# Normalising and turning x head by head instead of all at once, with weight chunks in the order of their use

## The diff under test

Each head now loads, normalises and turns only its own 171 rows of x (two tiles, 128 and 43 rows). Those of head h + 1 are handled inside head h: statistics after tile 4, normalisation after tile 5, transposes and conversion around tile 6. The reciprocal root comes from a power on GpSimd and one Newton step on VectorE instead of ScalarE's Sqrt. A weight chunk's index now runs over the row half of W first, groups are ordered by halves of the classes, and group pairs wait for two chunks each; the chunk of GpSimd is 7 instead of 2. Groups 12 and 13 hold three and four tiles instead of four and three, and ScalarE converts group 12 before the exponential of tile 0. The load of xp (x again, for the residual) stands behind those of the first tiles of adj. The memsets of the pads go from VectorE to GpSimd.

```diff
-PG = [(0, 4), (4, 3), (7, T - 7)]
+PG = [(0, 3), (3, 4), (7, T - 7)]
+HR = N // 8 + 2
+HROWS = ((0, P), (1, HR - P))
...
-        POOL_CHUNK = 2
+        POOL_CHUNK = 7
...
+        xT_ps = ps[:, 2, 0:DT * HR].rearrange("p (f n) -> p f n", f=DT)
...
@@ SyncE
+            def rows_in(h):
+
+                if h > 0:
+                    sp.wait_ge(s["xT_done"], h)
+                r0 = N // 8 * h
+                for t, k in HROWS:
+                    sp.dma_start(xh[0:k, t, :], x[r0 + t * P:r0 + t * P + k, :]).then_inc(s["x_loaded"], 16)
+
+            rows_in(0)
             for c in range(12):
-                w, ft, half = (Wk, Wq, Wv)[c // 4], c // 2 % 2, c % 2
+                w, ft, half = (Wk, Wq, Wv)[c // 4], c % 2, c // 2 % 2
...
                 if k == 2:
+                    rows_in(1)
+                    sp.dma_start(acc[:, 0:T - 1, :], xp[0:(T - 1) * P, :].rearrange("(t p) d -> p t d", p=P)).then_inc(s["xp_loaded"], 16)
...
                     turn(h, t)
+                    if t == 8 and h < H - 2:
+                        rows_in(h + 2)
...
@@ GpSimd
+            def rows_guess(h):
+
+                pool.wait_ge(s["xvar_done"], h + 1)
+                gp.tensor_tensor(xrstd[:], xvar[:], minus_half[:], ALU.pow).then_inc(s["guess_done"], 1)
...
             for t in range(T):
                 pool.wait_ge(s["masks_scaled"], t + 1)
                 gp.tensor_tensor(bias[:, t, :], bias[:, t, :], masked[t % 2], ALU.add).then_inc(s["masks_ready"], 1)
+                if t == 6:
+                    rows_guess(1)
...
@@ ScalarE
+            def rows_hi(h):
+
+                act.wait_ge(s["xT_done"], h + 1)
+                copy(xnT[:, 0, :, 0:HR], xT_ps, S_X).then_inc(s["xT_hi"], 1)
...
                 for k in range(8):
-                    if k == 4 and first:
-                        weights_hi(range(8, 12))
                     group(h, k)
+                    if k % 2 == 1 and first:
+                        weights_hi(range(k + 3, k + 5))
...
+                group(h, 12)
                 probs(h, 0)
-                for k in range(12, GROUPS):
+                for k in range(13, GROUPS):
                     group(h, k)
...
+                    if t == 6 and not last:
+                        rows_hi(h + 1)
...
@@ VectorE
+            def rows_scale(h):
+
+                dve.wait_ge(s["x_loaded"], 32 * (h + 1))
+                for t, k in HROWS:
+                    V.bn_stats(xstats[0:k, t, :], xh[0:k, t, :]).then_inc(s["stats_done"], 1)
...
+                dve.wait_ge(s["xvar_done"], h + 1)
+                dve.wait_ge(s["guess_done"], h + 1)
+                V.tensor_tensor(xhalf[:], xrstd[:], xrstd[:], ALU.mult).then_inc(s["square_done"], 1)
...
+            def rows_normal(h):
+
+                dve.wait_ge(s["rstd_done"], h + 1)
+                for t, k in HROWS:
+                    V.tensor_scalar(xh[0:k, t, :], xh[0:k, t, :], xmeanvar[0:k, t, 0:1], xrstd[0:k, t:t + 1], ALU.subtract, ALU.mult
+                                    ).then_inc(s["xn_ready"], 1)
+
+            def rows_lo(h):
+
+                dve.wait_ge(s["xT_hi"], h + 1)
+                V.scalar_tensor_tensor(xnT[:, 1, :, 0:HR], xT_ps, S_X, xnT[:, 0, :, 0:HR], ALU.mult, ALU.subtract).then_inc(s["xT_lo"], 1)
...
+                    if t == 4 and not last:
+                        rows_scale(h + 1)
+                    if t == 5 and not last:
+                        rows_normal(h + 1)
                     if t >= LAG:
                         gather_rows(h, t - LAG)
...
+                    if t == 6 and not last:
+                        rows_lo(h + 1)
...
@@ TensorE
+            def rows_turned(h):
+
+                for t, k in HROWS:
+                    pe.wait_ge(s["xn_ready"], 2 * h + t + 1)
+                    for ft in range(DT):
+                        last = M.transpose(xT_ps[:, ft, t * P:t * P + k], xh[0:k, t, ft * P:(ft + 1) * P], ident[0:k, 0:k])
+                last.then_inc(s["xT_done"], 1)
...
-                if first and k % 4 == 0:
-                    pe.wait_ge(s["w_lo"], k + 3)
-                    pe.wait_ge(s["w_lo_pool"], 1)
+                if k == 0:
+                    pe.wait_ge(s["xT_lo"], h + 1)
+                if first and k % 2 == 0:
+                    pe.wait_ge(s["w_lo"], k + 2 - (POOL_CHUNK < k + 2))
+                    if POOL_CHUNK // 2 == k // 2:
+                        pe.wait_ge(s["w_lo_pool"], 1)
...
                     pe.wait_ge(s["logits_done"], T * h + t - 1)
+                    if t == 8 and h < H - 1:
+                        pe.wait_ge(s["xT_lo"], h + 2)
...
                     if t >= LAG:
                         attend(h, t - LAG)
+                    if t == 6 and h < H - 1:
+                        pe.wait_ge(s["logits_done"], T * h + 7)
+                        rows_turned(h + 1)
```

More of the change, by code:

```diff
@@ L44 @@
 QW = NP
+HR = N // 8 + 2
+HROWS = ((0, P), (1, HR - P))
+XW = 176
 CH = [(0, 512), (512, 512), (1024, N - 1024)]
-PG = [(0, 4), (4, 3), (7, T - 7)]
+PG = [(0, 3), (3, 4), (7, T - 7)]
 XR, YR = 4, 4
@@ L88, in sem @@
             return ctx.enter_context(nc.semaphore(name))
-        ARENA = 198528 // 2
+        ARENA = 195328 // 2
         arena = sb("arena", [P, ARENA], F16)
@@ L107, in build @@
         norm = sb("norm", [P, 1], F32)
+        xstats = sb("xstats", [P, 2, 6], F32)
+        xmeanvar = sb("xmeanvar", [P, 2, 2], F32)
+        xvar = sb("xvar", [P, 2], F32)
+        xrstd = sb("xrstd", [P, 2], F32)
+        xhalf = sb("xhalf", [P, 2], F32)
+        minus_half = sb("minus_half", [P, 2], F32)
         stats = sb("stats", [P, T, 6], F32)
@@ L116, in build @@
         wk_s, wq_s, wv_s = wqkv
-        xnT = m.take(2 * DT * NP, F16).rearrange("p (s f n) -> p s f n", s=2, f=DT)
+        xnT = m.take(2 * DT * XW, F16).rearrange("p (s f n) -> p s f n", s=2, f=DT)
+        xh = m.take(2 * D, F32).rearrange("p (t d) -> p t d", d=D)
         kT = m.take(2 * DT * QW, F16).rearrange("p (s f n) -> p s f n", s=2, f=DT)
-        at_q = m.at
         qT = m.take(2 * DT * QW, F16).rearrange("p (s f n) -> p s f n", s=2, f=DT)
-        m2 = Map(arena)
-        m2.at = at_q
-        xn = m2.take(T * D, F32).rearrange("p (t d) -> p t d", d=D)
         v_or_probT = m.take(2 * DT * QW, F16)
@@ L231, in build @@
         token_ps, gate_ps = ps[:, 4, 0:BLOCKS], ps[:, 5, 0:BLOCKS]
-        names = """consts_ready x_tail_zero xp_loaded x_loaded0 x_loaded b1_loaded stats_done meanvar_done var_done std_done rstd_done
+        names = """consts_ready x_tail_zero xp_loaded x_loaded b1_loaded stats_done meanvar_done xmean_set half_set xvar_done guess_done square_done part_done half_done rstd_done
             xn_ready xT_done xT_hi xT_lo b1_done b1_ready w_hi w_lo w_scaled w_lo_pool
@@ L266, in class_out @@
         def class_out(k, j):
-            first = CLASS_N[4 * (k % 2) + 2 * (j // 2)]
+            half = k // 2 % 2
+            first = CLASS_N[4 * half + 2 * (j // 2)]
             at = first * (j % 2)
-            return ps[:, PAIR[k] + j // 2, at:at + CLASS_N[4 * (k % 2) + j]]
+            return ps[:, PAIR[k] + j // 2, at:at + CLASS_N[4 * half + j]]
         def group_io(k, part):
@@ L277, in group_io @@
             buf, q = (kT, qT, vT)[k // 4], k % 4
-            half = q % 2
+            half = q // 2
             n = CLASS_N[4 * half] + CLASS_N[4 * half + 1]
             at = HALF_AT[half]
-            dst = buf[:, part, q // 2, at:at + 2 * n].rearrange("p (b n) -> p b n", b=2)
+            dst = buf[:, part, q % 2, at:at + 2 * n].rearrange("p (b n) -> p b n", b=2)
             return dst, ps[:, PAIR[k]:PAIR[k] + 2, 0:n], S_Q / (S_X * S_W)
@@ L311, in _ @@
         def _(sp):
[L313 to L317, removed]
+            def rows_in(h):
[5 more added lines that the diff above has]
+            rows_in(0)
             for c in range(12):
-                w, ft, half = (Wk, Wq, Wv)[c // 4], c // 2 % 2, c % 2
+                w, ft, half = (Wk, Wq, Wv)[c // 4], c % 2, c // 2 % 2
                 sp.dma_start(w_in[c], w[ft * P:(ft + 1) * P, half * 1024:(half + 1) * 1024]).then_inc(w_loaded[c], 16)
+                if c == 3:
+                    sp.dma_start(b1rows, b1.rearrange("e (f p) -> (e f) p", p=P)).then_inc(s["b1_loaded"], 16)
             def wout(h):
@@ L420, in _ @@
             gp.memset(zero[:], 0.0).then_inc(s["consts_ready"], 1)
+            def rows_guess(h):
+                pool.wait_ge(s["xvar_done"], h + 1)
+                gp.tensor_tensor(xrstd[:], xvar[:], minus_half[:], ALU.pow).then_inc(s["guess_done"], 1)
+            gp.memset(minus_half[:], -0.5).then_inc(s["half_set"], 1)
+            pool.wait_ge(s["half_set"], 1)
             gp.memset(prow[:, :, N:NP], 0.0).then_inc(s["prob_pad"], 1)
+            gp.memset(qT[:, :, :, N:QW], 0.0).then_inc(s["pads_ready"], 1)
+            gp.memset(vT[:, :, :, N:QW], 0.0).then_inc(s["pads_ready"], 1)
+            rows_guess(0)
             pool.wait_ge(s["consts_ready"], 5)
@@ L428, in _ @@
```

(138 more changed lines are left out.)

12 lines of the change are left out of this document (4 added, 8 removed).

## What the kernel has to compute

```python
def _layernorm(x, axis=-1, eps=1e-05):
    m = jnp.mean(x, axis=axis, keepdims=True)
    v = jnp.var(x, axis=axis, keepdims=True)
    return (x - m) / jnp.sqrt(v + eps)

# _L0_gnn_ref(x, adj, adj, Wq, Wk, Wv, Wout); Wq, Wk, Wv: 256 x 2048
q = (x @ Wq).reshape(h, n, d)      # no transpose: head h holds
k = (x @ Wk).reshape(h, n, d)      # the products of 1/8 of the rows of x
v = (x @ Wv).reshape(h, n, d)
a = jnp.einsum('hnd,hmd->hnm', q, k) * scale
a = a + spatial_encoding + edge_encoding
mask = spatial_encoding == 0.0
a = jnp.where(mask, -1000000.0, a)
a = jax.nn.softmax(a, axis=-1)
a = jnp.where(mask, 0.0, a)
out = jnp.einsum('hnm,hmd->hnd', a, v)
out = out.transpose(1, 0, 2).reshape(n, h * d)
return out @ Wout

x = x + _L0_gnn_ref(_layernorm(x, axis=-1), adj, adj, Wq, Wk, Wv, Wout)
x = x + _L0_ffn_ref(_layernorm(x, axis=-1)[None], Wg, bg, W1, b1, W2, b2)[0]
```

## Where the time went without the edit

| | us |
|---|---|
| median of 3 runs | 1137.56 |
| the profiled execution's own time | 1139.91 |
| its span | 1138.3 |
| PE busy | 1037.3 (91%) |
| DVE busy | 686.3 (60%) |
| ACT busy | 457.8 (40%) |
| POOL busy | 351.2 (31%) |

### One profiled run, no edit

How to read it: one execution, slowest core, us unless ns; L and a number is a source line. 1 busy time by engine, 2 the same in 40 slices (tenths; PEclk the granted TensorE clock), 3 DMA queues, 4 the chain that set the end, 5 groups by cost and what they waited for, 6 DMA issues and landing times.

```text
span 1138.3 us, 24658 instructions
## 1 busy us (share of the span) xinstructions
PE 1037.3 (91%) x9736; PEld 830.5 (73%) x9737; DVE 686.3 (60%) x1175; ACT 457.8 (40%) x690; POOL 351.2 (31%) x228
## 2 busy tenths in 40 slices
PE   2799999999999999999999999999999804999996
PEld 1767696789678867977796779678867604999895
DVE  6769845654655475457545654565466726666664
ACT  4545534442443343344434442443344511333332
POOL 1225336114520622251235014420500003444442
PEclk9899999999999999999999999999999956999998
DMA  7725544664567277536654664577355892222222
GB/s 281 298 44 106 103 122 120 135 130 131 119 127 156 75 147 141 125 107 127 141 128 117 132 122 120 128 128 152 127 103 103 240 422 94 45 47 46 46 47 24
DMA packets 287319, 145.34 MB, mean 128 GB/s; under 512 B 256426, under 2 KB 276114, under 8 KB 286076
## 3 DMA queue, kind: packets, MB, share of 16 engines
q1 hardware_dynamic: 274052, 116.61, 44.8%
q0 software_dynamic: 10176, 24.39, 8.2%
q10 hardware_dynamic: 3000, 3.04, 0.8%
HBM read 56.94 MB, written 23.61 MB: 71 GB/s over the span
## 4 chain that ended last, share of the span: by engine, by line
PE 77%; DMA 4%; DVE 3%; ACT 2%; issue 1%; ACTq 0%; POOLq 0%; DVEq 0%; SPq 0%
PE ps L1003 51%; PE ps L1088 17%; PE ps L1092 8%; DMA yn_rows_dram<-arena 3%; DVE arena L697 1%; ACT arena L538 1%; ACT arena L514 1%; DVE arena L744 1%; DMA arena<-arena 1%; PE ps L1172 1%; DVE arena L887 0%; DMA out_dram<-arena 0%; PE ps L1139 0%; DVE acc L982 0%; POOLq L83 0%
## 5 line engine op out<-in xcount | busy, mean ns | idle before, releaser
L1003 PE MATMUL ps<-arena 128*128 128x169 f16 (+7 forms) x6570 | 715.9, 269 | 46.7 <-ACT arena L514 14.3
L1003 PEld LDWEIGHTS ps<-arena 128*128 128x128 f16 (+1 forms) x6570 | 531.7, 99 | 212.8 <-issue 28.8
L1088 PE MATMUL ps<-arena 128*128 128x256 f16 (+1 forms) x1936 | 227.1, 273 | 1.6 <-DMA arena<-arena 1.3
L538 ACT ACTIVATE arena<-arena,shift 128x1354 f32<-128x1354 f32 x88 | 125.5, 1426 | 255.9 <-DVE arena L710 193.4
L697 DVE CUSTOM_DVE_ANT_0 arena<-ps,arena 128x1354 f32<-128x1354 f32 x88 | 137.9, 1567 | 140.5 <-PE ps L1003 102.5
L1088 PEld LDWEIGHTS ps<-arena 128*128 128x128 f16 (+1 forms) x1936 | 189.6, 98 | 28.2 <-DVE acc L720 2.2
L443 POOL TENSOR_TENSOR arena<-arena,wscale 128x1024 f32<-128x1024 f32 x32 | 62.5, 1952 | 432.4 <-DMA arena<-in_L_ffn_W_dram 363.6
L514 ACT ACTIVATE arena<-arena 128x1354 f16<-128x1354 f32 (+3 forms) x131 | 152.7, 1176 | 81.5 <-DMA arena<-arena 63.7
L744 DVE SCALAR_TENSOR_TENSOR arena<-ps,arena 128x678 f16<-128x678 f32 (+3 forms) x120 | 108.6, 916 | 122.9 <-ACT arena L514 122.9
L514 ACT ACTIVATE arena<-ps 128x678 f16<-128x678 f32 (+4 forms) x137 | 101.8, 751 | 193.6 <-PE ps L1003 175.8
L710 DVE TENSOR_TENSOR arena<-arena 128x1354 f16<-128x1354 f32 x88 | 151.3, 1719 | 45.4 <-DMA arena<-arena 38.3
(11 more groups left out here) (132 smaller groups left out, 333.8 us busy)
## 6 DMA issues: line engine op xcount, KB each, us to landing
arena<-in_L_ffn_W_dram SPq DMA_DIRECT2D x32, 512.0 KB, 4.2
w_split_dram<-arena POOLq DMA_DIRECT2D x32, 512.0 KB, 4.4
arena<-w_split_dram SPq DMA_DIRECT2D x8, 2048.0 KB, 19.0
arena<-in_adj_dram SPq DMA_DIRECT2D x1, 4062.0 KB, 13.8
arena<-arena SPq DMA_TRANSPOSE x176, 3.7
arena<-in_L_gnn_Wk_dram SPq DMA_DIRECT2D x4, 512.0 KB, 9.1
arena<-in_L_gnn_Wq_dram SPq DMA_DIRECT2D x4, 512.0 KB, 12.3
arena<-in_L_gnn_Wv_dram SPq DMA_DIRECT2D x4, 512.0 KB, 15.3
```

The lines of the kernel that those rows point to most:

```text
L538: A.activation(prob[:, 0:N], logits, ACT.Exp, bias=shift[:], scale=1.0 / HALF, accum_out=col(sums, t)).then_inc(s["exp_done"], 1)
L1003: last = M.matmul(dst, lhs(a), rhs(b), start=start and n == 0, stop=stop and n == 2)
L1088: last = M.matmul(out_ps, probT[0:k, i % 2, 0, c * P:(c + 1) * P], vo[0:k, b, c, :], start=c == 0 and b == 0, stop=False)
```

## Forecast, written ahead of the run

It took TensorE to bound the steady heads, but not the first 62 us. From 1137.6 us it subtracted 18 (start) and 8 (group 12), added 6.5 (transposes) and 3 (head 0): about 1121 us, range 1112 to 1130 us.

## Measured

The edit saved 0.95% of the run time.

The changed kernel takes 1127.3 us (median of 4 runs, 1125.53 to 1128.95) beside 1138.22 us for the kernel before in the same rounds: a ratio of 0.9905, with a 95% interval of 0.9885 to 0.9924, or about 11 us less. The profiled execution has a span of 1127.2 us beside 1138.3 us.

The account below looks back on a forecast made before the run.

Parts of the forecast that it names:

- The start: Before the first scores: first projection at about 11 us, phase still about 33 us long, first scores end near 44.5 us; 18 us gained.
- The wait for the weight chunk that GpSimd splits: In the first projections: GpSimd's chunk, 4.1 us in two operations, now holds back groups 6 and 7.
- The smaller and earlier group 12: ScalarE converts a smaller group 12 before the exponential, removing TensorE's 1.08 us wait; about 8 us gained over eight heads.
- The transposes: Four fp32 transposes for each of seven heads, about 0.23 us each, in a TensorE-bound stretch; 6.5 us cost.
- Head 0: Busy VectorE also stands still some 5 us for GpSimd's guess behind a 3.6 us mask addition; 3 us reach TensorE.
- The way to be slower that the prediction named: Guess wait, row 6 gate and turned-rows wait stop TensorE 4 us more in seven heads: 28 us, 1149 us; slower 0.04.

## Looking back

### Why the prediction was right in its range, and which terms were off

The main cause of the 11 us is the earlier start: the first projection starts at 11.78 instead of 29.60 us, and the first scores are there 15.6 us earlier. That a shift of the start reaches the end was tested: with a 1.4 MB load put ahead of the first rows, the first projection started 5.7 us later and the kernel took 4.6 us more (ratio to the kernel before 0.9945 against 0.9905). The second part is 7.6 us from the smaller and earlier group 12, the first of the three groups that multiply v by Wout. Against these, head 0 gave back 10.5 us from its first scores to head 1's long run of projections, and the transposes of the later heads cost about 4 us.

The predicted time was 1121 us with a range of 1112 to 1130 us; 1127.3 us lies in it, but of the 16.5 us of forecast gain only 11 us came. The terms as measured, -15.6, -7.6, +10.5 and +4 us, give 8.7 us. So some 2 us of the gain come from places that no term names, and are in part luck: in the profiled executions the part from head 7's projections to the end is 3.5 us shorter. Group 12 explains 1.3 us of it (its share in each of the heads before), and 1.35 us is one block of 48 matmuls of the experts, before and after:

```profile
962.13 4.20 PE L1003 MATMUL ps<-arena 128*128 128x128 f16 x48 [2.78 <-ACT arena L624]
...
952.66 2.85 PE L1071 MATMUL ps<-arena 128*128 128x128 f16 x48 [2.65 <-ACT arena L662]
```

In five of the six variants of the changed kernel that were run, the same block took 4.10 to 4.48 us. The terms:

- **The start: 18 us forecast for the first scores, 15.6 us measured.** The start of the first projection was right (11 forecast, 11.78 us measured). The phase from there to the first scores was taken to stay 33 us long, and was 34.9 us. With GpSimd's mask additions cut to two columns it was 32.8 us. About 1.2 us of this difference is VectorE's second mask instruction, which took 2.42 us beside an addition and 0.86 us without; the other 1.0 us stands ahead of the first addition, in the projections (one run of 96 matmuls took 8.85 against 7.20 us, an earlier one 9.19 against 9.87 us), and so is not the edit's. The wait for the weight chunk that GpSimd splits was there as forecast: TensorE stood idle for 2.97 us.
- **Of the 17.8 us of earlier start of the projections, about 5.7 us are owed to the transfer** of 1.4 MB of x, by the run with a load of that size ahead. The other 12 us are then the statistics, scaling and turning of eleven tiles instead of two and the wait for two weight chunks instead of four; no run parts these two.
- **The smaller and earlier group 12: 8 us forecast, 7.6 us measured.** With only the sizes and the order of groups 12 and 13 put back, the ratio rose from 0.9905 to 0.9972 and the wait of 1.08 us was back in each of the seven later heads.
- **The transposes: 6.5 us forecast, about 4 us measured.** The four of a later head took 0.63 us together, and the scores behind them started 0.57 us after they had; seven times 0.57 us is 4.0 us. The price of 0.23 us each came from 14 transposes at the start. Half of the new ones have only 43 rows, and in most later heads none waits for its operand; which of these makes them cheaper was not tested.
- **Head 0: 3 us forecast, 10.5 us given back. This is the step that failed.** The prediction saw that VectorE would wait for GpSimd's power behind a mask addition (5 us forecast, 6.18 us measured) and let 3 us of it reach TensorE. It missed that the scaling of acc had moved behind a mask instruction: TensorE stood idle for 6.46 us at the first attention product until it was done. Putting the scaling back gave a ratio of 0.9857, moving the power one tile earlier gave 0.9869, both together 0.9841, and in all three head 1's long run of projections started at 150.0 to 150.1 us instead of 155.68 us. So these two placements cost 5.6 us of the 10.5. Either one put right brings all of it in head 0, and the second then brings nothing more there.
- **What holds head 0 behind them is VectorE's time beside GpSimd's additions, though that is not what the change added.** With both placements put right VectorE was busy for 39.10 of 40.80 us, and five of its instructions were 12.4 us longer than the same ones elsewhere. With GpSimd's additions cut to two columns (1352 columns of adj unmasked) these lengths were gone (0.86 us for each mask instruction, 1.57 us for each low part), the ratio fell to 0.9788, and head 0 took 98.0 instead of 108.96 us from its first scores to head 1's long run. But the kernel before has the same additions and took 98.49 us, with 18.4 us of such lengths in this stretch against 16.4 us in the changed kernel. It had no row work in head 0, no wait for a power there, and its acc was scaled in time. With both placements put right 4.9 us more than before are left; that they are the row work on a VectorE without time to spare is argued, not shown. How much of what the cut additions bring is VectorE being held up and how much is the mask's chain being shorter was not parted either.
- **The clock took a part.** Behind the idle 6.46 us the 22 matmuls of the first attention product took 3.95 us, where the same ones took 2.57 us later in the head; behind the 3.12 us in which TensorE waited for the maxima of tile 6 and the four transposes the scores took 5.89 us instead of 3.59 us. The granted clock in those stretches was 0.63 and 0.60, a mix of the levels 1.2 and 2.4 GHz, and 1.00 at 112.8 us:

```profile
71.07:75.00 3.93, 3.93 (x24) 2.92 (x25) 3.90 (x4) 0.00 (x0) 2.86 (x1) 0.63 0.00 0
...
103.40:109.20 5.80, 5.80 (x20) 2.39 (x20) 5.06 (x5) 4.33 (x5) 3.63 (x2) 0.60 0.57 105
112.80:116.20 3.40, 3.40 (x21) 1.73 (x19) 2.37 (x5) 2.17 (x3) 0.00 (x0) 1.00 1.02 189
```

  Together that is 3.7 us beside 11.4 us of waits. The third wait, of 1.79 us, cost nothing more: the matmuls behind it took 2.58 us. The price of a wait also differs between executions: with the power moved, the same 6.46 us were followed by 2.9 us of such loss instead of 1.4 us. The kernel before lost 1.7 us in this way behind its wait of 2.31 us at the end of head 0.
- **The way to be slower that the prediction named did not come.** It feared 4 us of new waits in each of seven heads. In heads 1 and 2 TensorE was busy for 106.40 of 106.40 us each; in the later ones only head 3 shows the wait ahead of the turned rows, 0.82 us, and took 1.7 us longer than its neighbours.

### What to carry to other kernels

Work that is taken off the start and spread over later stages is paid at the price of the stage where it lands: in the heads bound by TensorE the row work cost 0.57 us in most; in head 0, where VectorE has little time to spare, 4.9 us were left over even with the two placements put right. When a start is moved forward, look at what the first consumers need next and on which in-order engine it stands; a small instruction that opens a gate (the scaling, the power) belongs ahead of long ones that nobody waits for yet. Two placements that each seem to cost 4 to 5 us may stand on the same path, so test them alone and together before adding their prices. And before a long instruction is blamed for a loss, look whether the kernel before has it too.

### What the runs showed of the hardware that was not expected

VectorE and GpSimd hold each other up, by much of an instruction. A mask instruction on VectorE (one fp32 input in SBUF and constants) takes 0.86 us alone and 3.71 us when it starts 0.95 us into an addition of GpSimd: the addition ends at 68.71 us, the instruction 0.72 us later. That addition in its turn took 3.94 us, where others take 3.05 us: it starts 0.54 us into a VectorE instruction with two inputs. A VectorE instruction with two elements per partition took 2.91 us beside an addition, and 0.16 us otherwise. With the additions cut to two columns none of this was left. The Trainium skill, page "SBUF — State Buffer", section "Who interferes with whom", says that the two engines share a pair of ports that is locked for a whole instruction, by VectorE instructions with two SBUF inputs against GpSimd's reads and by those in a 2-port mode. The instruction with two elements has two SBUF inputs, and the trace agrees with the rule: 2.91 instead of 0.16 us. The mask instruction has one SBUF input and falls under it only if it runs in a 2-port mode. Its 0.86 us for 1354 columns, beside 1.57 us for the low part of as many, fit that, and so do the 3.71 us, but no row names the mode. VectorE's reductions of the scores, with one input in PSUM and one in SBUF, took 1.55 to 1.57 us beside additions as elsewhere.
